# 16-head attention: separate places for the takes from the spare PSUM bank, two buffers for biased q and k, and new places

**Profiler page.** One profiled execution on the slowest core, in us unless ns is written; L12 is line 12 of the kernel. 1 busy time (PEld: TensorE's weight loads), 2 busy tenths in 40 slices (PEclk: granted clock), 3 DMA queues, 4 the chain that ended last, 5 costly groups with the idle time before them and its releaser, 6 DMA issues.

```text
span 4438.9 us, 90701 instructions
## 1 busy us (share of the span) xinstructions
PE 4231.1 (95%) x28864; PEld 2596.5 (58%) x28864; DVE 3510.5 (79%) x8101; ACT 3091.3 (70%) x6997; POOL 2222.5 (50%) x3208
## 2 busy tenths in 40 slices
PE   5999999999999999699999999999999999999997
PEld 2223232323233222478788788887778878788886
DVE  3898989898888895477777777777788888888886
ACT  1687777777777787366767767677677676776764
POOL 6545454545545440355545555454455555555552
PEclk7899999999999999799999999999999999999999
DMA  2000000000000000110000000001111010110100
GB/s 83 11 11 20 11 21 11 23 9 23 9 24 17 6 16 13 50 30 28 21 27 22 24 28 22 25 24 35 33 38 31 28 33 28 34 32 28 33 23 27
DMA packets 133218, 112.49 MB, mean 25 GB/s; under 512 B 22344, under 2 KB 130716, under 8 KB 132764
## 3 DMA queue, kind: packets, MB, share of 16 engines
q1 hardware_dynamic: 128428, 106.15, 7.8%
q10 hardware_dynamic: 4336, 0.54, 0.1%
HBM read 70.46 MB, written 27.26 MB: 22 GB/s over the span
## 4 chain that ended last, share of the span: by engine, by line
PE 55%; DVE 2%; POOL 1%; ACT 1%; issue 1%; DMA 0%; SPq 0%; POOLq 0%; DVEq 0%; ACTq 0%
PE l_psum L906 11%; PE l_psum L907 11%; PE l_psum L908 11%; PE l_psum L1060 6%; PE l_psum L1086 5%; PE l_psum L1069 5%; PE l_psum L1048 3%; PE l_psum L1075 2%; PE l_psum L1101 1%; PE l_psum L1027 1%; DVE l_probs L1259 0%; POOL l_work_a L1369 0%; DVE l_x_out L1326 0%; POOL l_rot L1372 0%; DVE l_w L1223 0%
## 5 line engine op out<-in xcount | busy, mean ns | idle before, releaser
L477 DVE TENSOR_REDUCE a_row_max<-a_psum 128x1 f32<-128x512 f32 x2048 | 1304.8, 682 | 94.4 <-PE a_psum L363 80.1
L431 ACT ACTIVATE a_probs<-a_psum 128x512 f32<-128x512 f32 x2048 | 1131.8, 606 | 350.3 <-PE a_psum L379 347.3
L363 PE MATMUL a_psum<-a_stacks 48*128 48x512 f16 x2048 | 682.9, 387 | 8.6 <-DVE a_row_max L477 7.1
L379 PE MATMUL a_psum<-a_stacks 50*128 50x512 f16 x2048 | 650.5, 382 | 17.6 <-ACT a_probs L431 14.8
L386 PE MATMUL a_psum<-a_probs,a_v_ones 128*17 128x512 f32 x4096 | 539.0, 598 | 0.0
L379 PEld LDWEIGHTS a_psum<-a_stacks 50*128 50x128 f16 x2048 | 151.6, 93 | 643.3 <-issue 542.3
L1183 ACT ACTIVATE l_probs<-l_probs,l_neg_max 128x256 f32<-128x256 f32 (+1 forms) x1024 | 496.7, 490 | 11.0 <-DVE l_neg_max L1259 11.0
L1369 POOL TENSOR_TENSOR l_work_a<-l_work_a,l_work_b 128x512 f32<-128x512 f32 x256 | 394.6, 1541 | 185.5 <-DVE l_work_a L1249 183.7
L1176 ACT COPY l_probs_t<-l_psum 128x512 f32<-128x512 f32 (+1 forms) x512 | 284.7, 556 | 291.1 <-PE l_psum L1069 285.4
L1259 DVE CUSTOM_DVE_ANT_0 l_probs<-l_psum,b_mask 128x256 f32<-128x256 f32 (+1 forms) x1024 | 355.0, 403 | 123.8 <-PE l_psum L1060 122.5
L1361 POOL TENSOR_TENSOR l_inv_norm<-l_clipped,b_exponent 128x16 f32<-128x16 f32 x128 | 375.4, 2933 | 10.7
(11 more groups left out here) (146 smaller groups left out, 9809.9 us busy)
## 6 DMA issues: line engine op xcount, KB each, us to landing
l_x<-x_scratch SPq DMA_DIRECT2D x128, 128.0 KB, 4.7
l_rope<-rope_scratch SPq DMA_DIRECT2D x128, 128.0 KB, 4.1
a_x_in<-x SPq DMA_DIRECT2D x8, 1024.0 KB, 5.4
a_x_res<-x SPq DMA_DIRECT2D x8, 1024.0 KB, 5.4
x_scratch<-a_x_out SPq DMA_DIRECT2D x64, 128.0 KB, 1.7
x_scratch<-l_x_out SPq DMA_DIRECT2D x64, 128.0 KB, 3.9
l_x_in<-x_scratch SPq DMA_DIRECT2D x64, 128.0 KB, 4.4
out<-l_x_out SPq DMA_DIRECT2D x64, 128.0 KB, 1.7
```

Of the source, the lines that this page charges most:

```text
L363: pe.matmul(max_banks[s.n % 3], stacks[rows, s.slot, 0, pair, s.t * P:(s.t + 1) * P], stacks[rows, s.slot, 1, pair, s.part * HALF:(s.part ...
L379: pe.matmul(score_banks[s.n % 3], k_rows, q, start=True, stop=True).then_inc(scores_ready, 1)
L431: act.activation(probs[:, s.n % (2 * GRP)], score_banks[s.n % 3], ACT.Exp, scale=float(INV_SCALE)).then_inc(probs_ready, 1)
L477: dve.tensor_reduce(row_max[:, s.part, s.j, s.t:s.t + 1], max_banks[s.n % 3], AX.X, ALU.max, negate=True)\
```

**Old kernel.**

| | before |
|---|---|
| time, median of 3 runs | 4438.82 us (4437.38 to 4440.46) |
| profiled execution, own time | 4440.72 us |
| its span | 4438.9 us |
| TensorE (PE) busy over the span | 4231.1 us (95%) |
| VectorE (DVE) busy | 3510.5 us (79%) |
| ScalarE (ACT) busy | 3091.3 us (70%) |
| GpSimd (POOL) busy | 2222.5 us (50%) |

**Task.**

```python
q = (x @ Wq.T + bq).reshape(B, S, H, hd).transpose(0, 2, 1, 3)   # k and v likewise; H = 16, hd = 16
q = _apply_rope(q, cos, sin)
k = _apply_rope(k, cos, sin)
scores = jax.nn.softmax(jnp.einsum('bhqd,bhkd->bhqk', q, k) * inv_scale, axis=-1)
out = jnp.einsum('bhqk,bhkd->bhqd', scores, v)
out = out.transpose(0, 2, 1, 3).reshape(B, S, D)
x = _layernorm(x + out @ Wo.T)
...                                                              # then two layers of windowed attention and MLP
```

**Patch.** For nine kinds of step the copy out of PSUM becomes a step of its own, `take_<kind>`, put `LAG` slots behind the step that fills the bank; TensorE's part stays at the place of `AT`. All places of `AT` are new. The bias sum of q and k (`qk`) has two buffers in place of one, and waits for the rope of two steps back in place of one step back.

```diff
 AT = {
-    "split_hi": 0.32, "split_lo": 0.66, "out_transpose": 0.88, "x_transpose": 0.96,
-    "max_hi": 4.27, "qk_project": 4.65, "out_project": 5.96, "max_lo": 6.05,
-    "stack": 6.8, "values": 7.75, "v_project": 10.07, "divide": 10.51,
-    "divide_apply": 11.73, "norm_stats": 11.96, "rope_cos": 13.84, "norm_mean": 14.68,
-    "max_rows": 18.73, "rope_sin": 19.48, "rope": 19.95, "norm_apply": 20.21,
+    "split_hi": 0.39, "max_hi": 1.12, "out_transpose": 1.67, "split_lo": 1.72,
+    "x_transpose": 1.73, "qk_project": 3.51, "stack": 5.63, "max_lo": 5.93,
+    "values": 7.15, "v_project": 8.54, "out_project": 8.63, "norm_stats": 11.03,
+    "divide": 11.05, "divide_apply": 11.3, "rope_cos": 12.85, "rope_sin": 14.34,
+    "norm_mean": 14.51, "max_rows": 15.58, "rope": 19.0, "norm_apply": 32.83,
+}
+
+LAG = {
+    "divide": 0.09, "x_transpose": 0.12, "stack": 0.2, "max_rows": 0.4,
+    "v_project": 0.51, "values": 0.57, "qk_project": 0.67, "out_project": 0.81,
+    "out_transpose": 1.57,
 }
...
     def put(place, kind, misc=False, **at):
         timed.append((place, len(timed), kind, misc, at))
+        if kind in LAG:
+            timed.append((place + LAG[kind], len(timed), "take_" + kind, False, dict(at)))
...
+        if misc:
+            filled[kind, at["n"]] = at["m"]
+        if kind[5:] in LAG and kind[5:] != "values":
+            at["m"] = filled[kind[5:], at["n"]]
...
-        qk = sb("a_qk", [P, 2 * D])
+        qk = sb("a_qk", [P, 2, 2 * D])
...
-                        if s.kind == "x_transpose":
+                        if s.kind == "take_x_transpose":
                             act.wait_ge(misc_filled, s.m + 1)
...
-                        if s.kind == "qk_project":
+                        if s.kind == "take_qk_project":
                             dve.wait_ge(misc_filled, s.m + 1)
-                            if s.n:
-                                dve.wait_ge(cos_done, s.n)
-                                dve.wait_ge(sin_done, 2 * s.n)
-                            dve.tensor_tensor(qk[:], misc_bank[:, 0:2 * D], bias[:, 0:2 * D], ALU.add)\
+                            if s.n >= 2:
+                                dve.wait_ge(cos_done, s.n - 1)
+                                dve.wait_ge(sin_done, 2 * (s.n - 1))
+                            dve.tensor_tensor(qk[:, s.n % 2], misc_bank[:, 0:2 * D], bias[:, 0:2 * D], ALU.add)\
                                .then_inc(misc_taken, 1)
```

More of the change, by code:

```diff
@@ L139, in plan_attention @@
         finish(64.0 * (units + 1) + 16 * t, B - 1, t)
-    steps, count = [], {}
+    steps, count, filled = [], {}, {}
     for place, _, kind, misc, at in sorted(timed):
@@ L305, in _ @@
                             sp.dma_start(x_res[:, s.par], x_t[s.batch]).then_inc(residual_loaded, 16)
-                        if s.kind == "max_rows":
+                        if s.kind == "take_max_rows":
                             sp.wait_ge(misc_taken, s.m + 1)
@@ L415, in _ @@
                                .then_inc(misc_taken, 1)
-                        if s.kind == "stack":
+                        if s.kind == "take_stack":
                             act.wait_ge(misc_filled, s.m + 1)
@@ L432, in _ @@
                                            scale=float(INV_SCALE)).then_inc(probs_ready, 1)
-                        if s.kind == "values" and s.c % T == T - 1:
+                        if s.kind == "take_values" and s.c % T == T - 1:
                             half = s.c // T
@@ L439, in _ @@
                                .then_inc(values_copied, 1)
-                        if s.kind == "out_transpose":
+                        if s.kind == "take_out_transpose":
                             act.wait_ge(misc_filled, s.m + 1)
@@ L462, in _ @@
                                        .then_inc(tables_scaled, 1)
-                        if s.kind == "qk_project":
+                        if s.kind == "take_qk_project":
                             dve.wait_ge(misc_filled, s.m + 1)
-                            if s.n:
-                                dve.wait_ge(cos_done, s.n)
-                                dve.wait_ge(sin_done, 2 * s.n)
-                            dve.tensor_tensor(qk[:], misc_bank[:, 0:2 * D], bias[:, 0:2 * D], ALU.add)\
+                            if s.n >= 2:
+                                dve.wait_ge(cos_done, s.n - 1)
+                                dve.wait_ge(sin_done, 2 * (s.n - 1))
+                            dve.tensor_tensor(qk[:, s.n % 2], misc_bank[:, 0:2 * D], bias[:, 0:2 * D], ALU.add)\
                                .then_inc(misc_taken, 1)
                             qk_m = s.m
-                        if s.kind == "v_project":
+                        if s.kind == "take_v_project":
                             dve.wait_ge(misc_filled, s.m + 1)
@@ L494, in _ @@
                                .then_inc(max_lo, 1)
-                        if s.kind == "divide":
+                        if s.kind == "take_divide":
                             dve.wait_ge(misc_filled, s.m + 1)
@@ L505, in _ @@
                                .then_inc(misc_taken, 1)
-                        if s.kind == "out_project":
+                        if s.kind == "take_out_project":
                             dve.wait_ge(misc_filled, s.m + 1)
@@ L539, in _ @@
                             table = cos_t[:, s.t, :].unsqueeze(1).to_broadcast([P, 2 * H1, HD1])
-                            pool.tensor_tensor(heads(by_cos[:], 2 * H1), heads(qk[:], 2 * H1), table,
+                            pool.tensor_tensor(heads(by_cos[:], 2 * H1), heads(qk[:, s.n % 2], 2 * H1), table,
                                                ALU.mult).then_inc(cos_done, 1)
                         if s.kind == "rope_sin":
-                            pairs = qk[:].rearrange("p (h e two) -> p h e two", h=2 * H1, two=2)
+                            pairs = qk[:, s.n % 2].rearrange("p (h e two) -> p h e two", h=2 * H1, two=2)
                             outs = by_sin[:].rearrange("p (h e two) -> p h e two", h=2 * H1, two=2)
```

**Outcome.** Change in run time: +0.2%.

| | before | after |
|---|---|---|
| time, median | 4438.1 us (4430.11 to 4443.18, 20 runs) | 4446.01 us (4439.23 to 4451.22, 20 runs) |
| ratio, 95% interval | | 1.002 (1.0013 to 1.0026) |
| profiled execution, own time | 4440.72 us | 4449.89 us |
| its span | 4438.9 us | 4448.1 us |

The kernel became slower by 0.2%, about 8 us.

The account below looks back on a forecast made before the run. The prediction took VectorE (725.19 us busy of 800) and TensorE (766.48) as both near their limit in the attention. It summed 4439 - 35 - 2 + 10 = 4412 us, range 4365 to 4460.

Parts of the forecast that it names:

- 10 us of loss for the values ahead of the row-maximum block: Attention's value rounds: VectorE has one block less in hand over a matmul of about 1 us; 10 us added.
- the case against it: Each of 512 value rounds starves VectorE by 0.15 us: 77 us back, about 4480 us; chance of slower 0.31.
- 29 us of gain from the output projection's new place: Output projection ahead of a stack: gap widens from 0.84 to over two slots, removing TensorE's stall; 29 us, 64 cases.
- 6 us of gain from the v projection's new place: V projection ahead of the division's transposes: gap widens from 0.44 to over two slots; 6 us, 32 cases.
- 2 us from other places: Joining of the maxima, moved from the q and k sum, may cut reductions' 61.1 us wait for TensorE; 2 us.
- The lags by themselves do little.: Attention's delayed takes: VectorE still reaches the q and k sum behind the same reduction and waits; no gain counted.
- TensorE's stall behind q and k was to stay: Stack behind q and k: the 11.9 us stall stays, its gap being 2.15 slots before and 2.12 after.

**Why the prediction was wrong.**

The prediction was 4412 us, a gain of 27; measured were 4446 us against 4438, ratio 1.002 (1.0013 to 1.0026). The main cause of the outcome is the new order of the values' matmul: it stands ahead of the row-maximum block of its slot and not behind it. With that one order put back, the changed kernel took 4401.1 us, ratio to before 0.9917 (0.9903 to 0.9932). So the change is about -35 us from all the rest and +45 us from this order. Moved alone in the kernel before, the order cost 161 us.

- 10 us of loss for the values ahead of the row-maximum block. This is the step that failed. The prediction reasoned that VectorE would have one block less in hand over a matmul of about 1 us, gave 77 us as the case against it, and put 10 us into the sum without working it out; the term measured 45 us. The way was not the one that it had priced, either. It had nothing for TensorE's own time, and there the loss lies. Over the same work, from the first to the last copy of the values' bank, the attention took 1610.1 us with the new order and 1562.6 with it put back; of these 47.5 us, 46.1 are a longer busy time of TensorE (1576.5 against 1530.3 us) for the same matmuls. The plan puts the score block and the row-maximum block of one slot in opposite halves of TensorE's rows, and with the order put back the two start together where they are neighbours in its order. The values' matmul now stands between them, and behind it come a row-maximum block and a score of the same half, which started 0.23 us apart. Row-maximum blocks that start with a score fell from 1428 to 763 of 1948. VectorE did wait more, 73.5 against 1.9 us in 1200 us of attention, but TensorE's waits for VectorE to free one of these banks were only 1.1 us there.
- 29 us of gain from the output projection's new place. The direction was right and the size too large: moved alone it gained 12 us (ratio 0.9969, 0.9956 to 0.9982), and 17 us between the same two copies in the traces. TensorE's stall of 18.6 us in 41 cases did go, and its idle time fell by 28 us, as priced. But its busy time rose by 11 us for the same matmuls; why is open. A stall that went was priced as if the rest of TensorE's work would take no longer.
- 6 us of gain from the v projection's new place and 2 us from other places. The rest of the sum came to 37 us of gain without the values, and 35 us were measured, but the agreement is partly luck. With the output projection at 12 us, about 23 us have another source. TensorE's stall at the v projection, 4.8 us in 24 cases, did go, but that place was not moved alone. Moving the joining of the maxima alone gave nothing (ratio 1.001). Keeping it clear of GpSimd's cosine product gave at most 0.2% (0.999, 0.9979 to 1.0002). Which of the other places, or which two together, bring the remainder stays open.
- "The lags by themselves do little." In the steady part this held: with the new places alone, without lags and second buffer, the attention took 1610.7 us from the first to the last copy of the values, and 1610.1 with them. But the time was 4460.5 us, some 14 us more than with them, or about 10 at the same mean granted clock; 7 us of it are visible in the trace as a later start of the first batch. The argument speaks only of the slots of a unit and not of the preparation. There the lag puts the sum of q and k behind VectorE's early table products; without it these products came between the takes of q and k and of v, and TensorE waited for the v take. What the second buffer does by itself stays open.
- TensorE's stall behind q and k was to stay. It did: 11.9 us in 48 cases before and after.

The Trainium skill, in "TensorEngine Tiling (Array Packing)", section "Performance Considerations", gives row tiling as the way for contractions of at most 64 rows. The traces agree where blocks of opposite halves are neighbours: with the order put back, a score block of 50 rows and a row-maximum block of 48 behind the values start at the same moment (1623.38 us); with the new order, the score there started 0.23 us later.

**What to carry to other kernels.**

When a list of places orders several engines at once, look at what stands between neighbours in the order of each engine, above all at a long matmul that slides between two short ones that had run side by side. Compare busy times over the same work, not only waits: here the wait that grew was VectorE's, but the time was lost on TensorE. Do not price a removed stall in full; 28 us less of TensorE's idle time brought 17 us. And test a bundle of moved places by putting single orders back: here one order hid a gain of 0.8%.

**What the runs showed of the hardware.**

A VectorE join of 128x16 with both inputs in SBUF took 0.88 us while a GpSimd product of 128x512 ran and ended with it; moved out of the product's way it took 0.164 us on average in place of 0.536. The Trainium skill, in "SBUF — State Buffer", section "Who interferes with whom", says that a VectorE instruction with two SBUF inputs contends with a GpSimd instruction that reads SBUF, and that the port pair which the two share is an exclusive lock. The trace agrees.

The runs of the changed kernel spread by 12 us, more than the effect, and the mean granted clock went with it: 4448.7 to 4451.2 us in runs with a mean of 0.981 or 0.982 of full speed, 4439.2 to 4443.4 us in those with 0.984 to 0.986. In the stretch of attention from 900 to 1700 us the profiles show 1.00 throughout.
